# Cross attention and a routed FFN: the transfer that places the shift is issued by ScalarE instead of SyncE

### What is the reference?

```python
def attn(xn, ctx):                       # x is (32, 128, 128), ctx (32, 128, 96)
    q, k, v = xn @ Wq + bq, ctx @ Wk + bk, ctx @ Wv + bv       # 16 heads of 8
    attn = clip(einsum('bhqd,bhkd->bhqk', q, k) * 8 ** -0.5, -1e4, 1e4)
    return einsum('bhqk,bhkd->bqhd', softmax(attn), v) @ Wo + bo
def ffn(x):                              # 8 experts, the best 2 of each token, and a dense path
    rp, gp = softmax(x @ Wr + br), softmax(x @ Wg + bg)
    moe = sum over the 2 chosen e of weight_e * (relu(x @ W1[e] + b1[e]) @ W2[e] + b2[e])
    return rp[..., 0:1] * moe + rp[..., 1:2] * (relu(x @ D1 + d1b) @ D2 + d2b)
x = x + attn(layernorm(x), ctx)
x = x + ffn(layernorm(x))
```

### What was edited?

`send_shift` is taken out of SyncE's stream, with its six calls. Its wait for the copy, its wait for the slot of `q_diag` and its transfer are put behind the copy in ScalarE's `turn_copy`. `hold` is a wait with an empty instruction that carries it. Nothing else moves.

```diff
@@ SyncE
-            def send_shift(g, s, no):
-
-                q = Seq(g, s)
-                if not q.there:
-                    return
-                at = no[f"turn{s}"]
-                hold(sp, stage_copied[at.bank], at.at + 1)
-                if not (g.static and q.b < 2):
-                    hold(sp, st_filled, HG * q.b - HG)
-                sp.dma_start(q_diag[3 * D:3 * D + 2, q.slot, :, :, :].rearrange("p m j t -> p (m j t)").bitcast(F32),
-                             shiftT[:, q.slot, :]).then_inc(shift_placed[q.slot], 16)
...
                 q_diagonal(g, 1, no)
                 k_diagonal(g, 3, no)
-                send_shift(g, 1, no)
                 q_diagonal(g, 2, no)
                 k_diagonal(g, 4, no)
                 if post:
                     second_copy(g.plus(-1))
-                send_shift(g, 2, no)
                 q_diagonal(g, 3, no)
                 k_diagonal(g, 5, no)
-                send_shift(g, 3, no)
                 q_diagonal(g, 4, no)
                 k_diagonal(g, 6, no)
-                send_shift(g, 4, no)
@@ ScalarE, turn_copy
                 if not (g.static and q.b < 2):
                     act.wait_ge(shift_placed[q.slot], 16 * q.half)
                 act.copy(shiftT[:, q.slot, :], stage_bank[at.bank][0:2 * H, 0:P]).then_inc(stage_copied[at.bank], 1)
+                hold(act, stage_copied[at.bank], at.at + 1)
+                if not (g.static and q.b < 2):
+                    hold(act, st_filled, HG * q.b - HG)
+                act.dma_start(q_diag[3 * D:3 * D + 2, q.slot, :, :, :].rearrange("p m j t -> p (m j t)").bitcast(F32),
+                              shiftT[:, q.slot, :]).then_inc(shift_placed[q.slot], 16)
```

### What does the profiler show before the change?

The page is one execution under the profiler, slowest core; times in us unless marked ns, Lnnn a source line. Parts: engine busy times, 40 slices in busy tenths (PEclk is TensorE's granted clock), DMA queues, the critical chain, the costliest instruction groups (busy, mean ns, idle before and its releaser), DMA issues.

```text
span 518.2 us, 15268 instructions
## 1 busy us (share of the span) xinstructions
PE 444.3 (86%) x4314; PEld 340.1 (66%) x4315; DVE 313.5 (60%) x951; ACT 302.9 (58%) x766; POOL 213.2 (41%) x314
## 2 busy tenths in 40 slices
PE   2276888999999999999980889999999999999994
PEld 1143545656556656566650468989888898889993
DVE  4626688888898898888872635723332333333337
ACT  2134877768577775766840456656555565556672
POOL 6004105372754818447261060414444544455500
PEclk9977999999999999999996599999999999999998
DMA  5424554344443435344376210221222222122168
GB/s 151 126 57 89 129 134 80 90 111 89 111 100 85 110 82 125 77 101 95 76 200 103 60 42 22 69 58 49 62 65 64 66 61 66 54 75 61 37 223 264
DMA packets 83476, 48.19 MB, mean 93 GB/s; under 512 B 18292, under 2 KB 79298, under 8 KB 83442
## 3 DMA queue, kind: packets, MB, share of 16 engines
q1 hardware_dynamic: 77730, 36.87, 31.2%
q0 software_dynamic: 4416, 8.53, 5.0%
q10 hardware_dynamic: 1296, 2.36, 1.5%
HBM read 17.70 MB, written 11.67 MB: 57 GB/s over the span
## 4 chain that ended last, share of the span: by engine, by line
PE 55%; DVE 13%; issue 12%; SPq 6%; POOL 5%; ACT 3%; DMA 3%; DVEq 1%; POOLq 0%; ACTq 0%
PE bank L1210 17%; PE bank L1198 12%; PE bank L975 4%; PE bank L945 4%; PE bank L960 3%; PE bank L1035 3%; POOL routed_rows L615 2%; PE bank L1245 2%; PE bank L987 2%; POOL ln_rstd L550 1%; PE bank L1046 1%; DVE ln_raw L1286 1%; DVE tok L1296 1%; SPq L422 1%; SPq L389 1%
## 5 line engine op out<-in xcount | busy, mean ns | idle before, releaser
L907 ACT ACTIVATE probs<-bank,b_sb 128x128 f32<-128x128 f32 x416 | 118.8, 369 | 78.7 <-PE bank L1198 77.2
L1210 PE MATMUL bank<-w_sb,probs 128*128 (+1 forms) x832 | 117.9, 285 | 2.1 <-ACT probs L907 1.5
L1210 PEld LDWEIGHTS bank<-w_sb,probs 128*128 128x128 f32 x832 | 100.9, 191 | 6.4 <-issue 3.7
L683 POOL DMA_INDIRECT expert_out<-probs,row_all x72 | 69.7, 969 | 84.8 <-DVE probs L1695 83.1
L1348 DVE TENSOR_REDUCE score_max<-bank 128x4 f32<-128x512 f32 x128 | 87.0, 684 | 19.2 <-PE bank L945 17.9
L615 POOL DMA_INDIRECT routed_rows<-pay,slot_at x64 | 66.7, 1043 | 70.0 <-DVE slot_at L1484 47.1
L784 ACT ACTIVATE probs<-bank 128x512 f32<-128x512 f32 x128 | 72.6, 592 | 38.9 <-PE bank L960 20.3
L945 PE MATMUL bank<-k_diag,q_rows 128*128 128x512 f32 x128 | 57.8, 463 | 21.0 <-DMA k_diag<-k_rows 13.2
L1198 PE MATMUL bank<-xn,w_part 128*128 128x128 f16 x864 | 64.7, 220 | 6.6 <-issue 5.9
L1198 PEld LDWEIGHTS bank<-xn,w_part 128*128 x864 | 56.7, 98 | 12.0 <-issue 8.4
L960 PE MATMUL bank<-q_diag,k_rows 128*128 128x512 f32 x128 | 60.9, 486 | 3.7 <-DMA q_diag<-shiftT 1.9
(11 more groups left out here) (165 smaller groups left out, 647.9 us busy)
## 6 DMA issues: line engine op xcount, KB each, us to landing
k_diag<-k_rows SPq DMA_DIRECT2D x128, 64.0 KB
q_diag<-q_rows SPq DMA_DIRECT2D x96, 64.0 KB
row_all<-routed_rows SPq DMA_DIRECT2D x72, 65.0 KB
row_all<-in_L_ffn_W_dram ACTq DMA_DIRECT2D x8, 256.0 KB, 3.0
pay<-pay SPq DMA_DIRECT2D x8, 256.0 KB, 2.7
w_sb<-in_L_ffn_W_dram SPq DMA_DIRECT2D x8, 256.0 KB, 4.9
k_rows<-expert_out SPq DMA_DIRECT2D x4, 512.0 KB, 5.7
q_rows<-expert_out SPq DMA_DIRECT2D x4, 512.0 KB, 10.0
```

The source lines that it names most:

```text
L683: pool.indirect_dma_start(expert_out, bass.IndirectOffsetOnAxis(ap=row_sb[:, j, C + 1:ROW].bitcast(I32), axis=0), y_sb[:, j, :], None, bou ...
L907: act.activation(hid[:, parity(k), c, :], hid_bank[parity(k)][:, c * P:(c + 1) * P], ACT.Relu, bias=bias[:, c:c + 1]).then_inc(relu_done, 1)
L1210: mm = pe.matmul(y_bank[parity(k)][:, 0:C], hid[:, parity(k), c, :], w2_e[:, c * C:(c + 1) * C], start=(c == 0), stop=(c == FC - 1))
```

### How fast was the old version?

| | |
|---|---|
| time, median of 3 runs | 521.34 us (520.29 to 523.03) |
| profiled execution, its time | 519.97 us |
| its span | 518.2 us |
| busy TensorE (PE) | 444.3 us (86%) |
| busy VectorE (DVE) | 313.5 us (60%) |
| busy ScalarE (ACT) | 302.9 us (58%) |
| busy GpSimd (POOL) | 213.2 us (41%) |
| chain that ended last | PE 55%, DVE 13%, issue 12%, SPq 6%, POOL 5%, ACT 3%, DMA 3% |

### Faster or slower?

Slower: a run takes 2.1% more time than it did.

The changed kernel takes 533.55 us (median, 532.74 to 534.52); the kernel before took 522.18 us beside it (520.29 to 525.12). The ratio is 1.0213, 95% interval 1.016 to 1.0267: slower by 11.4 us. The profiled execution took 533.68 us, its span is 531.9 us.

A forecast was written before the change was run, and what follows sets the result against it. TensorE's in-order stream was taken to bound the attention, VectorE and ScalarE close behind. A third of 29 us of ScalarE delay, about 9.5 us, less at most 1.9 us won back, gave plus 8 us: 529 us, range 521.5 to 538.

The forecast's parts named there:

- TensorE's in-order stream bounds the attention and SyncE isn't waited for: Attention, about 44 to 305 us: TensorE busy 31.38 us of a 33 us group; the shift held it back 1.9 us.
- the next exponential would be about 0.90 us late: ScalarE after its copy of the shift: exponential starts 1.06 us after the copy instead of 0.16, 32 times, 29 us.
- a third of ScalarE's delay would reach the end: Whole attention: ScalarE's idle time absorbs part of the 29 us of delay; a third, about 9.5 us, is lost.
- the fourth turn has a few tenths of room: Exponential at 232.09, last of its sequence; clamp and value products follow at 233.62, so room is a few tenths.
- the first turn is as tight as the second: Copies of staged rows behind the first and second turn: as tight as the exponential at 232.09, a few tenths.
- up to 1.9 us would be won back: TensorE's waits for the shift: it lands earlier, q and k transfers leave earlier; at most 1.9 us won back.
- The prediction's other side: ScalarE's idle time swallows the 0.90 us, the issue proves shorter, landing is earlier: 519.5 us; within 0.5% had 0.18.

### Why was the prediction nearly right, and which terms it mis-sized?

The main cause: at each of the 32 turns ScalarE now waits for its own copy and issues a transfer before it may dispatch its next exponential, which starts 1.26 us after the copy's start instead of 0.16 (at the third turn of a group about 1.4 instead of 0.5). Behind the second and the fourth turn of a group TensorE needs ScalarE's next results at once, and there nearly all of the 1.10 us is lost: 0.90 and 0.97 us a group. With ScalarE issuing at those two turns alone the kernel took 534.03 us, as slow as the change at 533.55; with ScalarE issuing at the other two alone it took 522.38 us, as the kernel before at 522.32; with every issue moved behind the next exponential, 521.10 us.

- **That TensorE's in-order stream bounds the attention and SyncE isn't waited for** held for SyncE. The change cut the wait of TensorE for the shift from 1.9 us to none and its wait for the `k_diag` transfers from 13.2 us to 11.2, and won nothing that a time showed: with all transfers on ScalarE, but each issued one exponential later, the ratio to the kernel before was 0.9986 (0.9957 to 1.0015). For TensorE it held in part: it was busy for 29.84 us of a group of 31.49 (not of 33, a slip that enters no term), but from the first turn to the second the chain runs over other engines, as told below.
- **That the next exponential would be about 0.90 us late** was the right mechanism, mis-sized: it is 1.10 us. The issue was slightly cheaper than taken (0.62 us, not 0.68). But it starts 0.47 us after the copy's start, not 0.38, and the exponential starts 0.17 us after the issue's end, which the sum had left out: 0.47 + 0.62 + 0.17 = 1.26 us. With the wait alone on ScalarE and the issue on SyncE, the gap was 0.46 us and the kernel took 524.57 us, ratio 1.0031 (0.9996 to 1.0066); so the issue and the restart behind it, 0.80 us, are the costly part.
- **That a third of ScalarE's delay would reach the end** came out, but by luck: the third was taken without a working. Over the 32 turns of the two traces the instruction behind the copy starts 32.5 us later in sum, and 11.4 are 0.35 of that. The spread behind it was not foreseen. It isn't a third at each turn but nearly all at two turns and little or nothing at the other two.
- **That the fourth turn has a few tenths of room** was right in kind, and too much in size: the exponential there is the last of its sequence, the clamp follows, and in one group TensorE stood 0.66 us ahead of the value products. Of 1.10 us 0.97 were lost there, so the room is about 0.1 us; with the wait alone on ScalarE 0.21 of 0.30 us were lost.
- **That the first turn is as tight as the second** was wrong. The stretch from the first turn to the second took 11.18 to 11.20 us on the mean in every kernel, whether ScalarE issued there or not. It is closed by another chain, the normalisation of the tokens and their two halves on VectorE, GpSimd and ScalarE, for which TensorE waited 2.9 us in 7 waits both before and after.
- **That up to 1.9 us would be won back** was the second mis-sized term: nothing was won, and taking the 1.9 us off made the forecast 8 us where the loss was 11.4.

Moving transfers to another engine's queue moves issue time, and here it moved it to where it counts. The Trainium skill says in "DMA: Bandwidth & Descriptors", section "Issuing engines are not separate DMA queues", that starting transfers on several engines at once saves only the sequencer's time to start them. The runs agree as far as SyncE goes: without its 32 issues of 0.678 us, and with ScalarE's placed where they cost nothing that the time shows, the kernel took 521.10 us beside 522.32. On ScalarE, where the change put them, the kernel lost 11.4 us by them and their waits.

The prediction's other side, that ScalarE's idle time would swallow all of it, holds for the first turn, and nearly for the third. Behind that ScalarE has gaps in which its delay ends: in one group the second pair of exponentials behind the turn starts 3.23 us after the copy's start before the change (the copy at 222.48 us) and 3.31 in the changed kernel (the copy at 235.41), and ahead of the third pair ScalarE waits for TensorE anyway, 2.23 us and 1.96. These are the second and the third pair, in the kernel before and in the changed one:

```profile
225.71 1.06 ACT L784 ACTIVATE probs<-bank 128x512 f32<-128x512 f32 x2
229.00 1.09 ACT L784 ACTIVATE probs<-bank 128x512 f32<-128x512 f32 x2 [2.23 <-PE bank L975]
```

```profile
238.72 1.23 ACT L772 ACTIVATE probs<-bank 128x512 f32<-128x512 f32 x2
241.91 1.09 ACT L772 ACTIVATE probs<-bank 128x512 f32<-128x512 f32 x2 [1.96 <-PE bank L963]
```

### What carries over to other kernels?

A transfer that depends on an engine's own last result is not free to issue from that engine: here ScalarE waited for its copy, issued and restarted, and its next exponential was 1.10 us late for an issue of 0.62 us. Nor did the transfer start sooner at the two turns that cost the time: in the groups looked at SyncE had issued it 0.38 us after the copy's start, ScalarE did so after 0.47. If it has to be there, put one independent instruction between the producing instruction and the wait: here most of the issue then passed beside it, and 0.45 us of idle time were left behind it. And ScalarE, busy for 22.3 us of a group of 31.5, had no slack where another engine takes its results at once: read what the issuing engine's next two instructions feed, place by place.

### What did the runs show of the hardware?

An issue on ScalarE runs beside the activation that was dispatched ahead of it: with every issue moved behind the next exponential, an issue that started at 223.00 us lies within and behind an exponential of 222.69 to 223.27. What stands behind the issue starts only after it: ScalarE's next copy at 223.73, 0.11 us after the issue's end, and in the changed kernel the next exponential 0.17 us after it. In the Trainium skill, "Advanced Engine Details and Errata", section "Sequencer and Instruction Queues", engine instructions are pushed into a queue, a control instruction starts executing in ucode, and other engine instructions can be read and queued while that runs. If an issue is such a control instruction, the trace agrees for the exponential ahead of it, which ran on. For what stands behind it the measurement decides: it did not start earlier than the issue's end in either kernel's turns told of here.

The first issue of the shift on ScalarE took 1.275 us in the changed kernel, the next ones 0.62 to 0.66; why is not shown. It stands ahead of the loop, from 42.98 us on, and the copy of the turned context behind it started at 44.30 us, right after it.
